# Attention weights transposed by DMA instead of TensorE, with key blocks interleaved and the down weights' work moved behind attention

## What was changed

- Attention weights are no longer turned by TensorE and copied by ScalarE. SyncE issues one DMA transpose for each step, from the divided weights straight into the buffer that the output matmuls read. The weights have four buffers (three before) and the turned weights three (two before).
- The key rows are laid out in the input with own and other blocks of 128 interleaved, so the scores of a row block are one contiguous stretch, which takes between one and four PSUM banks of six, in a fixed pattern (two banks or four before). Cells use the last two banks. The causal mask is one matmul of 256 columns for each step (two of 128 before).
- The outputs of a pair follow its second step by four steps (two before).
- Only the magnitudes of the up weights are summed ahead of and early in attention; the threshold of up comes at step 7 (both came at step 47). The pieces have 1024 columns now, 128 in all: 48 in attention, 16 in the memory stage, and the 64 of the down weights in the up part. The 64 magnitude sums of the down weights go to the memory stage. Five magnitude sums (14 before) stand between the first keys and attention.
- As every stretch of input now mixes own and other rows, each of the 64 query units scales and stores the own half of its columns (32 units stored all of theirs before).

The diff, cut to its core:

```diff
...
-MAG_Q, MAG_KV = 48, 14
-
-
-SUM_STEP, THR_STEP, PIECE_STEP, LAST_PAIR = 45, 47, 50, 112
-
-FIRST_MEM = {123: [0], 124: [1], 125: [2], 126: [3], 127: [4], 128: [5], 129: [6, 7]}
+MAG_Q, MAG_KV = 57, 5
+
+SUM_STEP, THR_STEP, PIECE_STEP = 5, 7, 10
+
+
+S_BANKS = ((0, 1), (1, 1), (2, 2), (4, 2), (0, 3), (3, 3), (0, 4), (2, 4))
+
+LAG = 4
+
+
+LAST_PAIR = 112
+FIRST_MEM = {123: [0], 124: [1], 125: [2], 126: [3], 127: [4], 128: [5], 129: [6], 130: [7]}
...
+NA, NM, NP = 48, 64, 128
+
+
+def pieces_a(step):
+
+    return max(0, min(NA, (step - PIECE_STEP + 1) * NA // 98))
+
+
+def pieces_m(i):
+
+    return NA + max(0, min(NM - NA, (i - 2) // 3))
+
+
+def mags_m(i):
+
+    return 64 + max(0, min(64, (i - 5) * 64 // 104))
+
+
+def pieces_u(c):
+
+    return NM + max(0, min(NP - NM, (c - 1) * 64 // 59))
...
-        pt = [tile("pt0", 128, 16 * 256, BF16, 81920), tile("pt1", 128, 16 * 256, BF16, 90112)]
-        pp = [tile("pp%d" % i, 128, S, BF16, 163840 + 4096 * i) for i in range(3)]
+        pt = [tile("pt%d" % i, 128, 16 * 256, BF16, at) for i, at in enumerate((81920, 90112, 176128))]
+        pp = [tile("pp%d" % i, 128, S, BF16, at) for i, at in enumerate((163840, 167936, 172032, 204800))]
...
-        areas, last_in, before = [], {0: -1, 1: -1}, []
+        last_in, score_pieces = [-1] * 6, []
         for step in range(NSTEP):
-            j = step % 8
-            area = (0, 1) if j >= 4 else (step % 2,)
-            areas.append(area)
-            before.append(max(last_in[a] for a in area))
-            for a in area:
-                last_in[a] = step
+            first, number = S_BANKS[step % 8]
+            banks = range(first, first + number)
+            score_pieces.append(sorted(((b, last_in[b]) for b in banks), key=lambda it: it[1]))
+            for b in banks:
+                last_in[b] = step
...
+            def turn(step):
+
+                i, half = divmod(step, 2)
+                blocks = 2 * (step % 8 + 1)
+                sy.wait_ge(n_v, step + 1)
+                if i >= 3:
+                    sy.wait_ge(ac_mm, CELL["o", i - 3, 0] + 1)
+                dst = pt[i % 3][:, 0:blocks * 256].rearrange("p (c w) -> p c w", w=256)
+                sy.dma_start(dst[:, :, half * 128:(half + 1) * 128], pp[step % 4][:, 0:blocks * 128], transpose=True
+                             ).then_inc(pt_in[step % 4], 16)
+
+            stored = 0
+            for step in range(NSTEP + 1):
+                if step:
+                    turn(step - 1)
+                if step == THR_STEP:
+                    sy.wait_ge(sw_red, 64)
+                    fetch(0)
+                    fetch(1)
+                while stored < pieces_a(step):
+                    store(stored)
+                    if stored + 2 < NA:
+                        fetch(stored + 2)
+                    stored += 1
+
+            sy.wait_ge(ac_mm, len(CELL))
+            fetch(NA)
+            fetch(NA + 1)
+            for i in range(4):
+                fetch_magnitude(64 + i)
+            fetched = 68
+            for i in range(120):
+                while stored < pieces_m(i):
+                    store(stored)
+                    if stored + 2 < NM:
+                        fetch(stored + 2)
+                    stored += 1
+                while fetched < min(128, mags_m(i) + 4):
+                    fetch_magnitude(fetched)
...
+            sy.wait_ge(cell_mm, UP)
+            fetch(NM)
+            fetch(NM + 1)
+            for c in range(64):
+                ss, j = divmod(c, 8)
+                if ss == 0 and j == 3:
+                    turn_x(7)
+                if ss and 1 <= j <= 4:
+                    turn_r(4 * (ss - 1) + j - 1)
+                while stored < pieces_u(c):
+                    store(stored)
+                    if stored + 2 < NP:
+                        fetch(stored + 2)
+                    stored += 1
+            for k in range(4):
+                turn_r(28 + k)
...
-                if before[step] >= 0:
-                    t.wait_ge(p_s, before[step] + 1)
-                dst = scores(step)
+                first = S_BANKS[j][0]
                 k0 = (h % 2) * S
                 qq = qT[:, h * OWN + j * 128: h * OWN + (j + 1) * 128]
-                for w in range(2):
-                    for c0 in range(0, n, CH):
-                        c1 = min(n, c0 + CH)
-                        t.matmul(dst[:, w, c0:c1], qq, kT[p % 2][:, k0 + w * OWN + c0: k0 + w * OWN + c1],
-                                 start=True, stop=(c1 < n))
-                for w in range(2):
-                    mm = t.matmul(dst[:, w, n - 128:n], idb[:], maskb[:, w * 128:(w + 1) * 128],
-                                  start=False, stop=True)
+                for b, last in score_pieces[step]:
+                    c0 = (b - first) * CH
+                    c1 = min(c0 + CH, 2 * n)
+                    if last >= 0:
+                        t.wait_ge(p_s, last + 1)
+                    mm = t.matmul(ps[b][:, 0:c1 - c0], qq, kT[p % 2][:, k0 + c0: k0 + c1],
+                                  start=True, stop=(c1 < 2 * n))
+                    if c1 == 2 * n:
+                        mm = t.matmul(ps[b][:, c1 - c0 - 256:c1 - c0], idb[:], maskb[:], start=False, stop=True)
                 mm.then_inc(s_mm, 1)
-
-            def weights_turned(step):
-                n = 128 * (step % 8 + 1)
-                t.wait_ge(n_v, step + 1)
-                for b, s0, s1 in pieces_of[step]:
-                    if b >= 2:
-                        t.wait_ge(pt_ev, b - 1)
-                    for s_ in range(s0, s1):
-                        c0 = (s_ % 2) * n + (s_ // 2) * 128
-                        mm = t.transpose(psb[6 + b % 2][:, (s_ - s0) * 128:(s_ - s0 + 1) * 128],
-                                         pp[step % 3][:, c0:c0 + 128], idb[:])
-                    mm.then_inc(tb_mm, 1)
 
             def outputs(i):
 
                 h, two = divmod(i, 4)
                 p = h // 2
                 step = 2 * i + 1
-                t.wait_ge(pt_ev, piece_end[step])
+                for st in (step - 1, step):
+                    t.wait_ge(pt_in[st % 4], 16 * (st // 4 + 1))
                 t.wait_ge(ac_ev, CELL["v", p, 8 + 2 * two + 1] + 1)
                 dst = free_cell(("o", i, 0))
                 blocks = 4 * two + 4
                 for s_ in range(blocks):
-                    kb = (s_ % 2) * 8 + s_ // 2
                     c0 = 0 if s_ < blocks - 2 else 128
-                    mm = t.matmul(dst[:, c0:256], vv[p % 2][:, kb * 256 + (h % 2) * 128: kb * 256 + (h % 2) * 128 + 128],
-                                  pt[i % 2][:, s_ * 256 + c0:(s_ + 1) * 256],
+                    mm = t.matmul(dst[:, c0:256], vv[p % 2][:, s_ * 256 + (h % 2) * 128: s_ * 256 + (h % 2) * 128 + 128],
+                                  pt[i % 3][:, s_ * 256 + c0:(s_ + 1) * 256],
                                   start=(s_ == 0), stop=(s_ == blocks - 1))
                 mm.then_inc(ac_mm, 1)
 
-            for step in range(NSTEP + 2):
+            for step in range(NSTEP + LAG):
...
-                if 1 <= step <= NSTEP:
-                    weights_turned(step - 1)
-                if step % 2 and step >= 3:
-                    outputs((step - 3) // 2)
+                if step % 2 and step > LAG:
+                    outputs((step - LAG - 1) // 2)
...
-            def weights_taken(step):
-                i, half = divmod(step, 2)
-                for b, s0, s1 in pieces_of[step]:
-                    s.wait_ge(tb_mm, b + 1)
-                    if i >= 2:
-                        s.wait_ge(ac_mm, CELL["o", i - 2, 0] + 1)
-                    dst = pt[i % 2][:, s0 * 256:s1 * 256].rearrange("p (c w) -> p c w", w=256)
-                    s.activation(dst[:, :, half * 128:(half + 1) * 128],
-                                 psb[6 + b % 2][:, 0:(s1 - s0) * 128].rearrange("p (c w) -> p c w", w=128), AF.Copy
-                                 ).then_inc(pt_ev, 1)
...
-                    if step >= 3:
-                        s.wait_ge(tb_mm, piece_end[step - 3])
-                    s.activation(pp[step % 3][:, 0:2 * n].rearrange("p (w c) -> p w c", w=2), scores(step), AF.Exp,
+                    if step >= 4:
+                        s.wait_ge(pt_in[step % 4], 16 * (step // 4))
+                    s.activation(pp[step % 4][:, 0:2 * n], scores(step), AF.Exp,
                                  bias=nmax[:, step % 4:step % 4 + 1], accum_out=den[:, step % 4:step % 4 + 1]
                                  ).then_inc(p_s, 1)
                 for cell in cells:
                     taken(cell)
...
-                for _ in range(min(2 if step % 8 < 4 else 1, 128 - mags)):
+                if mags < 64:
                     magnitude(mags)
                     mags += 1
                 if step == SUM_STEP - 1:
-                    mean_parts()
+                    mean_parts(0)
                 if step == SUM_STEP + 1:
-                    thresholds()
```

(115 more changed lines are left out.)

144 lines of the change are left out of this document (69 added, 75 removed).

## The program it belongs to

```
q, k, v = x @ w_q.T, x @ w_k.T, x @ w_v.T
sigma_q = elu(q) + 1
per_mem = einsum('bsd,mde->mbse', sigma_q, memories) / clip(einsum('bsd,md->mbs', sigma_q, memory_norms), eps)
mem_out = einsum(per_mem over m, softmax(raw.mean(-1), axis=0))      # 4 memories of 2048 x 2048
local_out = softmax(causal(q_h @ k_h.T * 128 ** -0.5)) @ v_h                 # per head
g = sigmoid(gate)
x = layernorm(x + (g * mem_out + (1 - g) * local_out) @ w_o.T)

def bitlinear(x, w):            # w: mean magnitude s; every weight becomes -s, 0 or s
    return act_quant(x) @ weight_quant(w).T
x = layernorm(x + bitlinear(square(relu(bitlinear(x, w_up))), w_down))
```

## Where the time went without the edit

| | us |
|---|---|
| time before, median of 3 runs | 2208.14 |
| lowest and highest of them | 2006.12, 2292.51 |
| time of the profiled execution | 2009.15 |
| its span, slowest core (core 3) | 2007.6 |
| span of the shortest core (core 7) | 1968.7 |
| PE busy | 1936.2 (96%) |
| DVE busy | 1012.4 (50%) |
| ACT busy | 580.2 (29%) |

### One profiled run, no edit

One profiled execution on the slowest core, in us unless ns is written; L12 is line 12 of the kernel. 1 busy time (PEld: TensorE's weight loads), 2 busy tenths in 40 slices (PEclk: granted clock), 3 DMA queues, 4 the chain that ended last, 5 costly groups with the idle time before them and its releaser, 6 DMA issues.

```text
span 2007.6 us, 30595 instructions; the slowest of 8 cores (1968.7 to 2007.6 us)
## 1 busy us (share of the span) xinstructions
PE 1936.2 (96%) x11354; PEld 1039.5 (52%) x11354; DVE 1012.4 (50%) x1411; ACT 580.2 (29%) x919; POOL 101.5 (5%) x186
## 2 busy tenths in 40 slices
PE   4999996999999999999899999999999999999998
PEld 1333444776867768677544444444444444444443
DVE  1323664777656777674425656563356533332222
ACT  1222331566655666556600000000022211110000
POOL 3000000000000000001111001000100000000000
PEclk9888998999999999999999999999999999999999
DMA  9933986665544555654579988886955513262211
GB/s 159 174 71 105 257 225 179 197 190 169 158 116 127 153 152 135 167 151 106 106 151 228 213 196 208 216 198 121 212 187 139 155 37 117 57 188 85 84 42 42
DMA packets 118971, 299.93 MB, mean 149 GB/s; under 512 B 58667, under 2 KB 62892, under 8 KB 102828
## 3 DMA queue, kind: packets, MB, share of 16 engines
q0 software_dynamic: 25184, 121.66, 30.2%
q1 hardware_dynamic: 93644, 176.32, 29.0%
HBM read 323.13 MB, written 37.75 MB: 180 GB/s over the span
## 4 chain that ended last, share of the span: by engine, by line
PE 86%; DMA 6%; DVE 3%; ACT 2%; issue 2%; POOL 0%; DVEq 0%; ACTq 0%; POOLq 0%; SPq 0%
PE ps_all L563 22%; PE ps_all L504 12%; PE ps_all L726 11%; PE ps_all L712 10%; PE ps_all L533 10%; PE ps_all L523 9%; PE ps_all L581 3%; PE ps_all L596 3%; PE ps_all L612 3%; DMA yb<-x_own 2%; DMA xTb<-xB 2%; DMA swst<-wupB 1%; PE ps_all L675 1%; DVE nmax L934 1%; PE ps_all L584 1%
## 5 line engine op out<-in xcount | busy, mean ns | idle before, releaser
L563 PE MATMUL ps_all<-mem,sigT 128*128 128x512 bf16 x2048 | 445.3, 379 | 0.7 <-ACT lsT L764 0.7
L563 PEld LDWEIGHTS ps_all<-mem,sigT 128*128 128x128 bf16 x2048 | 199.5, 98 | 237.8 <-issue 0.9
L504 PE MATMUL ps_all<-xTb,wq 128*128 128x512 bf16 x1024 | 260.2, 418 | 26.2 <-DMA xTb<-xB 25.5
L934 DVE TENSOR_REDUCE nmax<-ps_all 128x1 f32<-128x256 f32 (+7 forms) x128 | 173.7, 1357 | 173.5 <-PE ps_all L584 168.5
L533 PE MATMUL ps_all<-vw,xTb 128*128 128x256 bf16 x2048 | 236.8, 274 | 15.7 <-ACT vv L764 15.0
L523 PE MATMUL ps_all<-xTb,kw 128*128 128x512 bf16 x1024 | 230.7, 379 | 0.0
L712 PE MATMUL ps_all<-wup,xqT 128*128 128x512 fp8e4 x1024 | 221.5, 379 | 1.7 <-DVE yb L994 1.7
L726 PE MATMUL ps_all<-wdn,rqT 128*128 128x512 fp8e4 x1024 | 221.3, 379 | 0.9 <-DMA wdn<-wdn 0.9
L533 PEld LDWEIGHTS ps_all<-vw,xTb 128*128 128x128 bf16 x2048 | 198.9, 98 | 39.1 <-issue 16.1
L504 PEld LDWEIGHTS ps_all<-xTb,wq 128*128 128x128 bf16 x1024 | 104.0, 104 | 172.3 <-issue 122.7
L801 ACT ACTIVATE pp<-ps_all,nmax 128x256 bf16<-128x256 f32 (+7 forms) x128 | 156.5, 1223 | 106.7 <-DVE nmax L934 105.8
(11 more groups left out here) (125 smaller groups left out, 1504.3 us busy)
## 6 DMA issues: line engine op xcount, KB each, us to landing
swst<-wupB SPq DMA_DIRECT2D x64, 512.0 KB, 5.4
swst<-wdnB SPq DMA_DIRECT2D x64, 512.0 KB, 5.0
mem<-memB POOLq DMA_DIRECT2D x64, 512.0 KB, 15.4
wstM<-wdnB SPq DMA_DIRECT2D x32, 1024.0 KB, 12.8
wstA<-wupB SPq DMA_DIRECT2D x30, 1024.0 KB, 6.8
wq<-wqB POOLq DMA_DIRECT2D x16, 512.0 KB, 50.9
xTb<-xB POOLq DMA_DIRECT2D x16, 512.0 KB, 57.3
kw<-wkB POOLq DMA_DIRECT2D x8, 1024.0 KB, 11.6
```

What stands on the lines that cost most here:

```text
L504: mm = t.matmul(ps[n % 4][:, 0:CH], wq[oc][:, dc * 128:(dc + 1) * 128], xTb[:, lc * 8192 + dc * CH: lc * 8192 + (dc + 1) * CH], start=(dc ...
L563: mm = t.matmul(dst[:, 0:CH], sigT[:, dc * OWN + ss * 128: dc * OWN + (ss + 1) * 128], memt[mem_slot(k)][:, dc * CH:(dc + 1) * CH], start= ...
L934: v.tensor_reduce(nmax[:, c:c + 1], scores(step), AX.XY, ALU.max, negate=True).then_inc(mx_v, 1)
```

## Expected

The prediction took attention to be bound by TensorE: 2009 us in the profiled execution, less 109 us saved, plus 20 us given back, makes 1920 us, between 1885 and 1990.

## On the chip

New time over old: 1.047, so slower.

The changed kernel took 2087.35 us (median of four runs, 2082.7 to 2094.2). Its ratio to the kernel before is 1.047, with an interval of 1.035 to 1.058: slower by 4.7%.

A forecast was written before the change was run, and what follows sets the result against it.

The forecast's parts named there:

- 109 us off the time before: Mostly attention: TensorE's transposes with waits 95 us, merged mask and score matmuls 5 us, ScalarE's first wait about 9 us.
- 20 us given back: Losses allowed: 8 us in attention, 12 us in the up part and at the start of down.
- what leaves TensorE leaves the time: Attention: TensorE is the bound, so its removed transposes save 95 us and merged matmuls 5 us, if other engines keep up.
- the up part's price: Up part and start of down: VectorE's 64 added pieces, two fetch buffers and late last down weights cost 12 us.
- the late last weights: End of up, start of down: the last down weights reach SBUF late, within the 12 us allowed.
- late transposes: Attention: DMA transposes late now and then, plus block 7's scores waiting for block 6's exponential, cost 8 us together.
- 12 us, of slack: Attention: outputs now have over two steps, some 12 us, to wait for their transposes.
- the rival that the prediction named: Attention: SyncE's transposes do not overlap, a step needs about 5.8 us, not 4.6; about 2060 us; slower given 0.05.

## Review

### Why the prediction was wrong

The forecast was 1920 us, faster by 4%: 109 us off the time before, 20 us given back. Measured were 2087 us, slower by 4.7%.

**The main cause.** The down weights' work, moved from the attention and memory stages into the up part, makes the up and the down part together 67 us longer: 446 us before, 513 us after by the medians over the cores. With that work left out altogether, and two smaller faults mended, both parts returned to 443 to 446 us on every core and the kernel took 1970.8 us, 0.7% under the kernel before; with the work in, the same two mended and two buffers added to it, it took 2016.3 us, 1.5% over. Two other losses, each tested alone, ate the gain of attention: stalls of the transposes, and late stores in the query stage. Against the forecast, though not against the kernel before, attention is the largest miss: 59 to 121 us over the forecast's sum there. By the medians over the cores the stages moved by 26 us (queries), -12 us (attention) and 67 us (up and down).

**Right in kind, failed in size: what leaves TensorE leaves the time; 100 us booked, about 50 us measured.** TensorE was the bound in attention, and the 1152 transposes and ScalarE's 149 us of copies went. The forecast took the transposes' 85 us busy, 10 us of waiting before them and 5 us of merged score and mask matmuls off the time, 100 us, 12.5 us for each of the eight pairs of heads. Where no transpose was stuck, at full granted clock, a pair of heads took 82 to 83 us before (one of them 84 to 85; the first and the last pair left aside) and 76 us after: some 6.3 us less, an estimated 50 us in all. On core 1 TensorE's busy time in such a pair fell by 8.1 us in the mean of four, and its idle time rose by 1.6 us, short waits for ScalarE. The trace before shows why 85 us was too much: TensorE's groups of matmuls in attention have 746 us of busy time between them on core 3, and TensorE was busy 659 us of the 687. The records of neighbouring groups overlap, so a group takes less with it than its own row says. On the least disturbed core attention shrank from 683 to 641 us; without its two long waits at the end, 7.4 and 20.2 us, it would be 613 us (an estimate, from these numbers), still 31 us over the forecast's 582.

**Failed: the up part's price, 12 us allowed, 67 us measured.** The prediction saw both halves, the two buffers of 512 KB and the late last weights, called them nearly a full load, and put 12 us on them without a sum; the figure beside it is VectorE's busy time. The rows allowed a better sum: with two buffers a buffer comes round only after fetch, two operations and store; 5 us to land and 2.0 us to compute are 7 us for two pieces, 3.5 us for one. TensorE's cell takes 3.5 us and needs 1.08 pieces, so the ring alone asks for 3.8 us a cell, before VectorE's in-order queue (64 evictions of 0.7 us, the roundings, the small operations at each block's end) and before any late landing. Measured were 4.2 us a cell. Four buffers brought the up part from 268 to 241 us and VectorE's waits for fetches from 44 us to between 4 and 7 us. The down part's 23 us are one wait: the load of 2 MB (10.6 us) may start only when the last piece has been stored, and the second half of another block of down weights queues behind it.

**Failed: attention was to give back 8 us for late transposes; stalls took far more.** By the forecast's sum attention should have gone from 683 to about 582 us; the cores took 641 to 703. Beside the saving that was half as large, this is the step that allowed 8 us. It took the landing of a transpose in a quiet stage (3.1 and 5.8 us) for attention, and set over two steps, 12 us, of slack beside it. The median landing stayed small, 3.9 to 4.5 us on the eight cores, and the rival that the prediction named, transposes that queue one behind another at every step, did not occur. What occurred was rarer and longer: 15 to 18 landings of over 10 us on each core before 840 us, the longest 39 us, beside GpSimd's loads of key and value weights, and one of 33 to 46 us at the end of attention. Before the end they stopped TensorE up to three times on a core, for 6 to 23 us, on other steps on each core and on one core not at all, and the metric takes the worst of eight. With those loads and the transposes kept apart, no landing before 840 us took over 8.3 us, attention took 649 to 663 us on all cores (641 to 703 before that edit) and the kernel 2060 us instead of 2087. One stall of 19 to 32 us at the end of attention, beside the loads of sigma and memories, stayed on every core of every run; that these loads cause it is argued from the others, and no run moved them.

**Failed: the query stage was not in the sum; it lost 26 us.** The prediction listed no cost for storing half of each of 64 units instead of all of 32. The bytes are the same, but the own half is two pieces of 128 columns, so a store is 256 packets of 256 bytes instead of 128 of 1 KB. While GpSimd's queue is full, such a store of 64 KB took 13.8 us to land (core 2), against 8.6 us for 128 KB in the kernel before, and with three buffers VectorE waited for it 40 us in all. With the own columns side by side, 128 packets of 512 bytes, it took 8.7 us, the waits went, and the stage ended 16 us sooner. The Trainium skill, page "DMA: Bandwidth & Descriptors", section "Queues, rings and completion order", says that a DMA engine goes round between the queues that have work and changes only at the end of a packet. The trace agrees in direction: under load the landing went with the packets of the profile and not with the bytes (128 packets 8.6 and 8.7 us, 256 packets 13.8 us). But the page's packet holds several descriptors, and that each row of a store counts as one is not shown. Short rows alone were not the price: at its quickest the store of 256 packets landed in 1.6 us on the same core.

**The balance of the slowest core.** Before, a core at the clock of most took 270 us of queries, 683 of attention, 224 up, 222 down. After, the slowest took 294, 703, 264 and 246: 24 + 20 + 40 + 24 = 108 us more, against 2082 - 1974 = 108 us of span.

**Still open.** How long a stall lasts: with SyncE's fetches in attention cut to 16 of 1024 columns, four cores still had slow stretches before 850 us, but of 5 us at most instead of up to 32, in a single profile. And the last 15 us of the up part with four buffers: on the three cores read, TensorE has one wait of 12, 18 and 29 us behind VectorE. On all three VectorE stood at that time for a DMA transpose of the squares (12.1, 16.3 and 27.7 us), issued 3 to 4 us after GpSimd's load of down weights, which looks like the stall of attention again; no run kept those two apart.

### What to carry to other kernels

Before taking work off a bounding engine, ask what the engine's whole busy time is against the sum of its groups: where the records overlap, a group is worth less than its row. Before moving streamed work beside a stage that TensorE bounds, price the ring of each buffer (landing, compute, store) against the stage's pace, and not the engine's busy share: an engine at 74% was the bound. A transfer that the critical path waits for needs slack for its worst landing beside the other queues, on the worst of all cores, and not for its median in a quiet stage. And count packets, not bytes, when a change cuts the rows of a store shorter.

### What the runs showed of the hardware

- DMA transposes between SBUF buffers beside a load of GpSimd's queue can slow down ninefold: 27 ns to 258 ns for a 256-byte packet, DMA share 1.15 at 45 GB/s, for up to 32 us on end; slow in 183 of 699 stretches of 2 us with such a load, in 2 of 1264 without. The Trainium skill, page "DMA: Bandwidth & Descriptors", section "Rules for kernel authors", says that a transpose next to ordinary DMAs needs nothing; it says so of corruption. In time it did need something here.
- In such a stall TensorE's granted clock was 0.51 of full speed over 20 us, near the 1.2 GHz level; the engine was busy 5.9 us of that stretch and 11.2 us of the 20 us before it. The score matmuls after it took up to 0.63 us instead of 0.38.
- The landing of a 64 or 128 KB store beside GpSimd's full queue went with its packets: 8.6 us for 128 of 1 KB, 8.7 us for 128 of 512 bytes, 13.8 us for 256 of 256 bytes.
- The median landing of the 128 transposes in attention (3.9 us on core 0) was close to that of the eight-block ones in the quiet stage before (3.1 us): as a rule they do not queue one behind another.
- The busy times of TensorE's groups overlap: 746 us by groups, 659 us by the engine, over the 687 us of attention before. Some 170 matmuls fewer in a pair of heads (16 steps) left the engine 8.3 us less busy.
